# Windowed attention on eight array tiles of 64 rows and 32 columns, groups written out, each softmax step over both banks

### Which function is being tuned?

```python
def local_attention(q, k, v):                 # w = 32
    bq = q.reshape(b, h, nw, w, d)
    bk2, bv2 = look(bk), look(bv)             # each window with the one before: 64 keys
    sim = jnp.einsum('bhwie,bhwje->bhwij', bq, bk2) * QK_SCALE
    sim = jnp.where(mask, -jnp.finfo(sim.dtype).max, sim)
    attn = jax.nn.softmax(sim, -1)
    out = jnp.einsum('bhwij,bhwje->bhwie', attn, bv2)
    return out.reshape(b, h, n, d)
...
for i in range(DEPTH):                        # 6
    x = attn_layer(shift_tokens(x), Wqkv[i], q_scale[i], k_scale[i], Wo[i]) + x
    x = ffn_layer(shift_tokens(x), ln_g[i], ln_b[i], W1[i], b1[i], W2[i], b2[i]) + x
```

### What was edited?

Each score or weighing matmul is split by head: 64 array rows by 32 array columns and a moving side of 64 columns, with the two heads going to two banks, so 64 matmuls stand where 32 stood. The zero halves of `k_t` and `values` go, and with them the second copy instruction of each value and key unit. `shift`, `exp`, `total` and `take_outs` each become one instruction over both banks, in an order by pairs of heads, behind one semaphore step. The mask is put behind all the waits instead of ahead of those for probabilities and values. The loop over the chunks of a layer is written out on all engines; the loop over layers stays.

```diff
-        k_t = sb("k_t", [P, 2, GROUPS, 2 * KEYS])
-        values = sb("values", [P, 2, 4, 2, GROUPS, DH])
-        neg_max, sums, inverse = sb("neg_max", [P, H]), sb("sums", [P, H]), sb("inverse", [P, H])
-        probs, probs_t = sb("probs", [P, S]), sb("probs_t", [P, GROUPS, P])
-        outs, outs_t = sb("outs", [P, S]), sb("outs_t", [P, 8, P])
+        k_t = sb("k_t", [P, 2, GROUPS, KEYS + WIN])
+        values = sb("values", [P, 2, 4, GROUPS, DH])
+        neg_max, sums, inverse = sb("neg_max", [P, GROUPS, 2]), sb("sums", [P, GROUPS, 2]), sb("inverse", [P, GROUPS, 2])
+        probs, probs_t = sb("probs", [P, GROUPS, 2, DH]), sb("probs_t", [P, GROUPS, P])
+        outs, outs_t = sb("outs", [P, GROUPS, 2, DH]), sb("outs_t", [P, 8, P])
...
-        score = lambda half: psum[:, half, :]
-        weighed_bank = lambda half: psum[:, 2 + half, :]
+        score = lambda h: psum[:, h, :]
+        weighed_bank = lambda h: psum[:, 2 + h, :]
+        by_pair = lambda b: psum[:, b:b + 2, :].rearrange("p h (g d) -> p g h d", d=DH)
+        rows = [slice(0, DH), slice(DH, P)]
...
+            def turn_pairs(src, bank):
+                for m in range(4):
+                    mm = pe.transpose(psum[:, bank, m * P:(m + 1) * P], src[:, m, :, :].rearrange("p h d -> p (h d)"), consts["ident"])
+                mm.then_inc(unit, 1)
...
-            def make_scores(half, p):
-                for g in range(half * HALF, (half + 1) * HALF):
-                    at = (g % HALF) * P
+            def make_scores(p):
+                for g in range(GROUPS):
                     for w in range(4):
-                        keys = k_t[:, p, g, :].rearrange("p (h k) -> p h k", k=KEYS)[:, :, WIN * w:WIN * w + DH]
-                        mm = pe.matmul(score(half)[windows[w], at:at + P], q_t[:, p, g, windows[w]], keys, start=False, stop=(g % HALF == HALF - 1))
+                        for h in range(2):
+                            mm = pe.matmul(score(h)[windows[w], g * DH:(g + 1) * DH], q_t[rows[h], p, g, windows[w]],
+                                           k_t[rows[h], p, g, WIN * w:WIN * w + DH], start=False, stop=(g == GROUPS - 1))
                 mm.then_inc(scored, 1)
...
             def weigh(p):
-                for half in range(2):
-                    for g in range(half * HALF, (half + 1) * HALF):
-                        at = (g % HALF) * P
-                        for w in range(4):
-                            mm = pe.matmul(weighed_bank(half)[windows[w], at:at + P], probs_t[:, g, windows[w]], values[:, p, w, :, g, :],
-                                           start=True, stop=True)
-                    mm.then_inc(weighed, 1)
+                for g in range(GROUPS):
+                    for w in range(4):
+                        for h in range(2):
+                            mm = pe.matmul(weighed_bank(h)[windows[w], g * DH:(g + 1) * DH], probs_t[rows[h], g, windows[w]],
+                                           values[rows[h], p, w, g, :], start=True, stop=True)
+                mm.then_inc(weighed, 1)
...
-                with pe.Fori(0, NCH) as u:
+                for u in range(NCH):
                     g = NCH * l + u
                     layer_ahead = l + (u + 1) // NCH
                     layer_behind = l + (u + NCH - 1) // NCH
                     for q in range(4):
                         p = q % 2
                         n = 4 * g + q
-                        for v in (M0, M1):
+                        for v in HEADS:
                             bank_free(g, q, v)
+                        pe.wait_ge(keys_staged, 32 * (n + 1))
+                        pe.wait_ge(values_staged, 128 * (n + 1))
+                        pe.wait_ge(act_took, count("act", g - (q == 0), (q - 1) % 4, PT1))
                         put_masks(4 * in_batch(u) + q)
-                        pe.wait_ge(act_took, count("act", g - (q == 0), (q - 1) % 4, PT1))
-                        pe.wait_ge(values_staged, 128 * (n + 1))
-                        for v in (E0, E1):
-                            bank_free(g, q, v)
                         weigh(1 - p)
-                        pe.wait_ge(keys_staged, 32 * (n + 1))
-                        for half in range(2):
-                            make_scores(half, p)
+                        make_scores(p)
...
                     window = 2 * (V0, V1).index(u) + 1
-                    act.activation(values[0:DH, slot, window, 0, :, :], by_head(src)[0:DH], ACT.Copy)
-                    dst, src, func = values[DH:P, slot, window, 1, :, :], by_head(src)[DH:P], ACT.Copy
+                    dst, src, func = values[:, slot, window, :, :], by_head(src), ACT.Copy
                 elif u in (KT0, KT1):
                     r = (KT0, KT1).index(u)
-                    act.activation(k_t[0:DH, slot, 4 * r:4 * r + 4, WIN:WIN + P], as_tiles[0:DH], ACT.Copy)
-                    dst, src, func = k_t[DH:P, slot, 4 * r:4 * r + 4, KEYS + WIN:KEYS + WIN + P], as_tiles[DH:P], ACT.Copy
+                    dst, src, func = k_t[:, slot, 4 * r:4 * r + 4, WIN:KEYS], as_tiles, ACT.Copy
...
-            def exp(half, n):
-                act.wait_ge(shifted, 2 * n + half + 1)
-                here = probs[:, half * CH:(half + 1) * CH]
+            def exp(n):
+                act.wait_ge(shifted, n + 1)
+                here = probs[:]
                 act.activation(here, here, ACT.Exp).then_inc(exped, 1)
...
-                with act.Fori(0, NCH) as u:
+                for u in range(NCH):
                     g = NCH * l + u
                     layer_behind = l + (u + NCH - 1) // NCH
                     for q in range(4):
                         n = 4 * g + q
                         for v in ACT_ORDER[q]:
-                            if v in (V0, V1):
-                                exp((V0, V1).index(v), n)
+                            if v == V1:
+                                exp(n)
...
-            def shift(half, n):
-                dve.wait_ge(scored, 2 * n + half + 1)
-                heads = slice(8 * half, 8 * half + 8)
-                dve.tensor_reduce(neg_max[:, heads], by_head(score(half)), AX.X, ALU.max, negate=True).then_inc(maxed, 1)
-                dve.wait_ge(maxed, 2 * n + half + 1)
-                dve.tensor_tensor(by_head(probs[:, half * CH:(half + 1) * CH]), by_head(score(half)),
-                                  neg_max[:, heads].unsqueeze(2).to_broadcast([P, 8, DH]), ALU.add).then_inc(shifted, 1)
-            def total(half, n):
-                dve.wait_ge(exped, 2 * n + half + 1)
-                dve.tensor_reduce(sums[:, 8 * half:8 * half + 8], by_head(probs[:, half * CH:(half + 1) * CH]), AX.X, ALU.add).then_inc(summed, 1)
+            def shift(n):
+                dve.wait_ge(scored, n + 1)
+                dve.tensor_reduce(neg_max[:], by_pair(0), AX.X, ALU.max, negate=True).then_inc(maxed, 1)
+                dve.wait_ge(maxed, n + 1)
+                dve.tensor_tensor(probs[:], by_pair(0), neg_max[:].unsqueeze(3).to_broadcast([P, GROUPS, 2, DH]), ALU.add).then_inc(shifted, 1)
+            def total(n):
+                dve.wait_ge(exped, n + 1)
+                dve.tensor_reduce(sums[:], probs[:], AX.X, ALU.add).then_inc(summed, 1)
             def invert(n):
-                dve.wait_ge(summed, 2 * n + 2)
+                dve.wait_ge(summed, n + 1)
                 dve.reciprocal(inverse[:], sums[:]).then_inc(inverted, 1)
             def take_outs(n):
                 dve.wait_ge(inverted, n + 1)
-                for half in range(2):
-                    dve.wait_ge(weighed, 2 * n + half + 1)
-                    dve.tensor_tensor(by_head(outs[:, half * CH:(half + 1) * CH]), by_head(weighed_bank(half)),
-                                      inverse[:, 8 * half:8 * half + 8].unsqueeze(2).to_broadcast([P, 8, DH]), ALU.mult).then_inc(out_left, 1)
+                dve.wait_ge(weighed, n + 1)
+                dve.tensor_tensor(outs[:], by_pair(2), inverse[:].unsqueeze(3).to_broadcast([P, GROUPS, 2, DH]), ALU.mult).then_inc(out_left, 1)
...
-                    for half in range(2):
-                        shift(half, n)
-                    for half in range(2):
-                        total(half, n)
+                    shift(n)
+                    total(n)
...
-                with dve.Fori(0, NCH - 1) as u:
-                    group(l, u)
-                group(l, NCH - 1, last=True)
+                for u in range(NCH):
+                    group(l, u, last=u == NCH - 1)
```

More of the change, by code:

```diff
@@ L1553, in stage_keys @@
                 for h in range(2):
-                    rows = slice(h * DH, (h + 1) * DH)
-                    sp.dma_start(k_t[rows, 1 - p, :, h * KEYS:h * KEYS + WIN], k_t[rows, p, :, bass.ds(h * KEYS + P + ends * (1 - 2 * h) * KEYS, WIN)]).then_inc(keys_staged, 16)
+                    sp.dma_start(k_t[rows[h], 1 - p, :, 0:WIN], k_t[rows[h], p, :, bass.ds(P + ends * WIN, WIN)]).then_inc(keys_staged, 16)
             def stage_values(to):
@@ L1560, in stage_values @@
```

(33 more changed lines are left out.)

### Where does the old version spend its time?

One profiled execution on the slowest core, in us unless ns is written; L12 is line 12 of the kernel. 1 busy time (PEld: TensorE's weight loads), 2 busy tenths in 40 slices (PEclk: granted clock), 3 DMA queues, 4 the chain that ended last, 5 costly groups with the idle time before them and its releaser, 6 DMA issues. The chain is left out here.

```text
span 7505.8 us, 161360 instructions
## 1 busy us (share of the span) xinstructions
PE 6795.0 (91%) x55494; PEld 3973.4 (53%) x55494; DVE 4951.0 (66%) x10360; ACT 4000.8 (53%) x7175; POOL 3189.1 (42%) x1555
## 2 busy tenths in 40 slices
PE   7999989989989999998799899998989989998998
PEld 3444444444544434443466666666666666666665
DVE  5667666766543355554677777777777777777775
ACT  3445444544423334444566666666666656666664
POOL 1101111011100001111677777767777777777775
PEclk9999999999989979998899999999999999999999
DMA  0000000000000000000212212222121122112122
GB/s 33 4 1 1 4 1 2 3 1 1 23 0 0 8 1 1 1 1 2 61 39 44 59 43 44 55 46 44 41 63 42 42 56 48 41 43 62 39 44 55
DMA packets 334341, 206.60 MB, mean 28 GB/s; under 512 B 240520, under 2 KB 268848, under 8 KB 333248
## 3 DMA queue, kind: packets, MB, share of 16 engines
q1 hardware_dynamic: 333632, 196.17, 11.1%
HBM read 39.70 MB, written 2.10 MB: 6 GB/s over the span
## 5 line engine op out<-in xcount | busy, mean ns | idle before, releaser
L1619 POOL TENSOR_TENSOR D_roped<-D_by_cos,D_by_sin 128x1024 f32<-128x1024 f32 x388 | 917.4, 2364 | 1025.5 <-DVE D_by_sin L1929 1021.7
L1621 POOL TENSOR_TENSOR D_rnorm<-D_norm_c,const_minus_half 128x16 f32<-128x16 f32 x388 | 1133.5, 2921 | 0.0
L1880 ACT ACTIVATE D_probs<-D_probs 128x512 f32<-128x512 f32 x384 | 241.7, 630 | 1089.9 <-DVE D_probs L1955 1085.2
L488 DVE TENSOR_REDUCE A_att_part_max<-A_psum 128x1 f32<-128x512 f32 x1024 | 660.5, 685 | 193.4 <-PE A_psum L372 193.1
L1625 POOL TENSOR_TENSOR D_roped<-D_roped,D_rnorm 128x1024 f32<-128x1024 f32 x388 | 737.9, 1902 | 59.2 <-POOL D_rnorm L1621 10.5
L478 POOL TENSOR_TENSOR A_att_inverse_wide<-A_att_inverse,A_att_one 128x512 f32<-128x512 f32 x64 | 66.5, 1039 | 1530.3 <-DVE A_att_inverse L499 1530.3
L381 PEld LDWEIGHTS A_psum<-const_ident,A_att_probs 128*128 128x128 f32 x4096 | 442.7, 142 | 428.2 <-issue 258.4
L1934 DVE TENSOR_REDUCE D_norm<-D_square 128x8 f32<-128x512 f32 x776 | 527.2, 679 | 200.5 <-ACT D_square L1866 200.5
L1866 ACT ACTIVATE D_square<-D_psum 128x512 f32<-128x512 f32 x776 | 467.5, 602 | 298.7 <-DVE D_by_sin L1929 179.7
L446 ACT ACTIVATE A_att_probs<-A_psum,A_att_neg_max 128x1024 f32<-128x1024 f32 x512 | 565.7, 1110 | 92.9 <-DVE A_att_neg_max L493 92.9
L449 ACT ACTIVATE A_att_probs_t<-A_psum 128x512 f32<-128x512 f32 x512 | 304.8, 595 | 581.0 <-PE A_psum L381 581.0
(11 more groups left out here) (262 smaller groups left out, 13829.7 us busy)
## 6 DMA issues: line engine op xcount, KB each, us to landing
D_values<-D_values SPq DMA_DIRECT2D x1544, 64.0 KB, 2.0
D_k_t<-D_k_t SPq DMA_DIRECT2D x386, 64.0 KB, 2.3
D_x_chunk<-D_xb SPq DMA_DIRECT2D x98, 128.0 KB, 2.3
D_x_tile<-D_xa SPq DMA_DIRECT2D x390, 32.0 KB, 1.8
D_table<-local_rotary SPq DMA_DIRECT2D x14, 640.0 KB, 7.3
B_w<-gated_w SPq DMA_DIRECT2D x2, 2048.0 KB, 10.4
D_q_w<-local_qkv SPq DMA_DIRECT2D x7, 512.0 KB, 3.3
D_k_w<-local_qkv SPq DMA_DIRECT2D x7, 512.0 KB, 5.6
```

The lines of the kernel that those rows point to most:

```text
L488: dve.tensor_reduce(self.part_max[:, h, c:c + 1], self.scores[h][:, c * CH:(c + 1) * CH], AX.X, ALU.max).then_inc(self.part_maxed, 1)
L1619: pool.tensor_tensor(roped[:, which, :], by_cos[:, which, :], by_sin[:, which, :], ALU.add).then_inc(cos_sin_added, 1)
L1621: pool.tensor_tensor(rnorm[:, which, :], norm2_c[:, which, :], consts["minus_half"][:, 0:H], ALU.pow).then_inc(rnorm_made, 1)
```

### How long did it take before?

| | before |
|---|---|
| median of three runs (lowest to highest) | 7519.84 us (7519.41 to 7522.08) |
| the profiled execution, its own time / its span | 7507.56 us / 7505.8 us |
| TensorE busy in the span | 6795.0 us, 91% |
| VectorE, ScalarE, GpSimd busy | 4951.0, 4000.8, 3189.1 us |
| local stack, from 3570 to 7500 us: TensorE busy | 3509.35 of 3930 us |
| same stretch: VectorE, ScalarE, GpSimd busy | 2912.89, 2443.48, 2819.30 us |
| same stretch: mean granted TensorE clock | 0.98 |

### What was predicted before the run?

In three of four tiles TensorE waits for the probability copies or the jump; with the feed-forward part it is itself the limit. 1.8 + 1.8 - 1.8 - 0.9 = 0.9 us a group, 43 us over 48 groups: 7477 us, range 7340 to 7720.

### What happened to the run time?

The edit cost 4.1% of the run time.

The changed kernel took 7830.06 us (median of four runs, 7815.96 to 7844.58) against 7519.62 us before: a ratio of 1.0413, 95% interval 1.0392 to 1.0435, 310 us slower. The profiled execution took 7823.81 us, with a span of 7822.0 us; TensorE was busy for 6814.1 us of it (87%).

The account below looks back on a forecast made before the run.

Parts of the forecast that it names:

- The softmax in one piece costs 1.0 us, of which halved key copies give back 0.7: Softmax over both banks: starts only after all scores; net loss 0.3 us in three tiles, 0.9 us a group.
- The first 1.8 us of the sum: Weighing and scores on TensorE, taken as 4.05 us a tile before: a gain of 1.8 us a group.
- slow issue: TensorE cannot issue load and matmul pairs faster than 28 ns, or 18 ns in a milder form; slower had chance 0.42.
- The jump's 1.83 us of idle goes: TensorE's loop jump: the 1.83 us of idle ahead of the mask in each group disappears, counted as 1.8 us gained.
- The mask's 0.6 us is exposed in three tiles, 1.8 us: Mask no longer hidden in the wait for copies: 0.6 us lost in each of three waiting tiles, 1.8 us.
- way to end slower: Weighing and scores: at 28 ns each tile loses 3.1 us, about 8050 us; at 18 ns, 7660 us; slower 0.42.

### Why was the prediction wrong?

The forecast was 7477 us, a gain of 43; the kernel took 7830 and lost 310. Five kernels add the parts of the change one after another, and took 7324.7, 7434.6, 7719.3, 7607.4 and 7830.1 us. As differences of ratios times 7520 us (each uncertain by some 20 us) the parts come to: groups written out -180 us, mask behind the waits +112, softmax over both banks +276, scores on eight tiles -113, weighing on eight tiles +215. The sum is +310. The main cause is the softmax step as one instruction over both banks, +276 us; weighing on eight tiles ahead of the scores is the second, +215 us. In the prediction, with 48 groups of four tiles, the softmax stood at +43 us and both matmul phases on eight tiles together at -86, where -113 and +215 make +102.

- **"The softmax in one piece costs 1.0 us, of which halved key copies give back 0.7": this step failed.** The first half of it was right: with the matmuls on four tiles, the way from the last score to the next rotary product grew from 4.05 to 5.21 us, 1.16 us, because by halves the maximum of the first half (from 6016.82 us) ran under the second half's matmuls (the scores ended at 6017.6 us) and the first exponential (6018.27 to 6018.90 us) under VectorE's work. But the prediction counted it in three of four tiles and left out the tile with the feed-forward part as bound by TensorE. There it cost most, 2.6 us: its matmuls wait for the same chain, through the normalised input, and part of them, 21 records of 120, then ran at a granted clock of 0.5 (over all of them 731 ns a record in place of 613, with a granted clock of 0.86 in place of 0.99). And little was given back: with keys and values on eight tiles, and so half of those copies gone, the way from the last score to the next mask fell by 0.1 to 0.6 us. The term came to 5.8 us a group (78.1 to 83.9), not 0.9.
- **The first 1.8 us of the sum, a gain in weighing and scores: this term failed too, and its sign was wrong.** No run shows it. What the runs showed in its place: on four tiles 28 ns a record (64 records in 1.77 us), and on eight tiles 10 ns (124 matmuls started within 1.2 us), but that rate did not hold over 256 loads and 256 matmuls in a row. In every tile TensorE paused amid the scores, 2.0 us in the mean, released by nothing that the profile shows. Weighing and scores together rose by 1.0 us a tile over the form on four tiles (4.3 to 5.3). With the two values units put between the bursts the pause fell to 0.2 us; with weighing back on four tiles, to 0.4 us. The prediction named slow issue as its rival, but as an even rate (18 or 28 ns a record), which no trace shows on eight tiles: it is a burst at 10 ns and then a halt.
- **"The jump's 1.83 us of idle goes": right, and too small.** With the groups written out and nothing else changed the kernel took 7324.72 us, 0.976 of the time before: 3.7 us a group. The idle ahead of the mask is only what shows in one line. The tile behind the jump also weighed slower: from weighing to the last score it took 4.8 us with the loop and 3.8 us written out. The rest of the 3.7 us was not traced.
- **"The mask's 0.6 us is exposed in three tiles, 1.8 us": near in its sum, wrong in its place.** It cost 2.0 us a group in the traces and 112 us in the time (2.3 us a group). But from one weighing to the next, the three tiles without the feed-forward part rose by only 0.1, 0.5 and 0.4 us, and the tile with it by 1.0 us: from weighing to the last score it took 4.7 us in place of 3.7, at a granted clock of 0.80 in place of 1.00. That the sum came out is in part luck.
- The prediction's way to end slower had two forms, about 8050 us at 28 ns a record and 7660 us at 18 ns; the measured time lies between them, for another reason: rates were good, and the main loss lay in a term that the prediction had put at 0.9 us. The 8050 does not add up either: 3.1 us in each of four tiles, with the other terms, gives about 8160 us.

The halts come at multiples of 256 records. If the records of TensorE's sequencer (its waits) are counted with the loads and the matmuls, three halts in a row, at 6016, 6035 and 6055 us, are 511 and 768 records apart. From 4000 to 7500 us the changed kernel halted 181 times for 0.3 us or more within weighing and scores, and 175 of the 180 distances from one such halt to the next are a whole multiple of 256 records, to within one. The profile's line of the instruction queue (packets, MB, share of 16 engines) is:

```profile
q8 instruction: 662, 10.85, 0.6%
```

That is 16 KB a packet. What a halt waits for, whether it is one of these packets, and how long one takes to come, was not measured and stays open. Not run either: scores on eight tiles with the softmax in halves, and weighing alone on eight tiles. The parts were added in one order only, so each price holds with the parts before it in place.

### What carries over to other kernels?

Where an engine's steps form a chain, a step cut in halves that overlap its neighbours can be worth more than the overhead of its second instruction: here the maximum took 0.69 us for each half and 1.22 us in one piece, and joining the halves cost 276 us. Count such a step in every tile, also in one that looks bound by another engine: the tile with the feed-forward part lost most. A burst of very short matmuls has to be priced by its length as well as its rate: here scores alone on eight tiles gained 113 us, and weighing on eight tiles right ahead of them lost 215. A long matmul phase between the two bursts cut the halts from 2.0 to 0.2 us a tile, but gained no time here (7855.5 us against 7830.1), as TensorE then waited for ScalarE's copies instead. Time each part of a bundle by itself: the part that was hardly argued for, written-out loops, gained most, 180 us.

### What did the runs show of the hardware?

TensorE started matmuls on eight array tiles every 10 ns (124 starts in 1.2 us), loads included, and on four tiles every 28 ns (64 starts in 1.77 us). With two bursts on eight tiles in a row, 256 loads and 256 matmuls, it halted once in each of 75 tiles, 2.0 us in the mean, and from 4000 to 7500 us 175 of 180 distances between halts were whole multiples of 256 instruction records, to within one. Hardware loops over the 48 groups cost the kernel before 3.7 us a round, nearly twice the idle that stands at TensorE's jump (1.83 us in one round, 2.0 us in the mean of 20).
